# Three-layer graph convolution and gated attention on one core: early row loads moved, the last product and its relu cut into halves

**Profile.** One profiled execution on the slowest core, in us unless ns is written; L12 is line 12 of the kernel. 1 busy time (PEld: TensorE's weight loads), 2 busy tenths in 40 slices (PEclk: granted clock), 3 DMA queues, 4 the chain that ended last, 5 costly groups with the idle time before them and its releaser, 6 DMA issues.

```text
span 2269.4 us, 26791 instructions
## 1 busy us (share of the span) xinstructions
PE 2139.5 (94%) x8450; PEld 1485.6 (65%) x8450; DVE 1808.6 (80%) x2761; ACT 1643.3 (72%) x2551; POOL 583.2 (26%) x217
## 2 busy tenths in 40 slices
PE   1979999999999999999999999999999999999997
PEld 0457666776578765777657776577665776578754
DVE  5378779887788877888888878889779887788854
ACT  4378776887768876688766877588776887656674
POOL 0001470015500164002630127101370015600264
PEclk8889999999999999999999999999999999999999
DMA  9333388435873368643784338843388434740001
GB/s 270 120 117 115 104 174 194 149 103 127 172 192 117 104 156 175 162 139 109 158 182 154 131 88 184 174 155 122 99 179 186 148 102 125 172 101 1 33 17 43
DMA packets 357723, 303.86 MB, mean 134 GB/s; under 512 B 25680, under 2 KB 316624, under 8 KB 357584
## 3 DMA queue, kind: packets, MB, share of 16 engines
q1 hardware_dynamic: 326544, 256.01, 44.1%
q10 hardware_dynamic: 31040, 46.15, 7.4%
HBM read 276.89 MB, written 25.17 MB: 133 GB/s over the span
## 4 chain that ended last, share of the span: by engine, by line
PE 79%; DVE 6%; ACT 5%; DMA 5%; issue 3%; SPq 1%; POOL 0%; ACTq 0%; DVEq 0%; POOLq 0%
PE ps_z L1123 16%; PE ps_z L1015 11%; PE ps_z L1017 10%; PE ps_z L1019 10%; PE ps_z L1007 7%; PE ps_e L1107 5%; PE ps_e L1109 5%; PE ps_e L1111 5%; PE ps_e L1031 4%; ACT deg_rows L517 3%; DMA deg_rows<-in_adj_dram 2%; ACT a_hi L568 2%; DVE a_lo L804 2%; DMA stage<-in_adj_dram 1%; DVE prob L945 1%
## 5 line engine op out<-in xcount | busy, mean ns | idle before, releaser
L804 DVE TENSOR_TENSOR a_lo<-adj_t,a_hi 128x1024 fp32r<-128x1024 f32 x574 | 691.7, 1233 | 55.6 <-ACT a_hi L568 53.9
L568 ACT ACTIVATE a_hi<-adj_t 128x1024 fp32r<-128x1024 f32 x542 | 557.0, 1050 | 122.7 <-PE ps_z L1019 111.7
L1157 POOL TENSOR_TENSOR prob<-prob,adj_t 128x2048 f32<-128x2048 f32 (+1 forms) x128 | 479.2, 3743 | 253.2 <-ACT prob L681 253.2
L1123 PE MATMUL ps_z<-prob,h_norm 128*128 128x512 f32 x1024 | 460.0, 593 | 13.6 <-issue 10.4
L1015 PE MATMUL ps_z<-a_hi,xs_lo 128*128 128x512 f32 x1268 | 427.4, 418 | 33.4 <-DVE gathered L855 22.1
L1017 PE MATMUL ps_z<-a_hi,xs_hi 128*128 128x512 f32 x1268 | 395.7, 393 | 0.0
L1019 PE MATMUL ps_z<-a_lo,xs_hi 128*128 128x512 f32 x1268 | 394.2, 392 | 0.0
L1146 POOL TENSOR_TENSOR feat<-feat,bias 128x512 f32<-128x512 f32 x32 | 59.4, 1856 | 1154.7 <-DVE xs_lo L789 1154.7
L1123 PEld LDWEIGHTS ps_z<-prob,h_norm 128*128 128x128 f32 x1024 | 192.4, 189 | 219.1 <-issue 210.6
L735 DVE STREAM_TRANSPOSE adj_t<-stage 128x1024 f32<-128x1024 f32 x224 | 269.9, 1228 | 40.4 <-DMA stage<-in_adj_dram 25.9
L1015 PEld LDWEIGHTS ps_z<-a_hi,xs_lo 128*128 128x128 f32 x1268 | 229.7, 190 | 109.9 <-issue 73.7
(11 more groups left out here) (99 smaller groups left out, 2118.2 us busy)
## 6 DMA issues: line engine op xcount, KB each, us to landing
stage<-in_adj_dram SPq DMA_DIRECT2D x896, 128.0 KB, 3.6
deg_rows<-in_adj_dram SPq DMA_DIRECT2D x168, 512.0 KB, 3.8
deg_rows<-in_adj_dram ACTq DMA_DIRECT2D x56, 512.0 KB, 4.6
first<-in_adj_dram ACTq DMA_DIRECT2D x32, 256.0 KB, 13.6
first<-in_adj_dram SPq DMA_DIRECT2D x32, 256.0 KB, 14.6
x_dram<-feat SPq DMA_DIRECT2D x32, 256.0 KB, 2.4
feat<-in_x_dram SPq DMA_DIRECT2D x60, 128.0 KB, 5.1
h_dram<-h_rows SPq DMA_DIRECT2D x40, 192.0 KB, 2.1
```

Of the source, the lines that this page charges most:

```text
L568: nc.scalar.activation(a_hi[BUFFER[u]][:], half_columns(t, h), ACT.Copy).then_inc(s_hi_act, 1)
L804: nc.vector.tensor_tensor(a_lo[BUFFER[u]][:], half_columns(t, h), a_hi[BUFFER[u]][:].bitcast(F32), ALU.subtract).then_inc(s_lo, 1)
L1123: last = nc.tensor.matmul(ps_z[g], h_norm[t % 2][:], natural(prob[t % RINGC][:], g), start=t == 0, stop=t == T - 1)
L1157: nc.gpsimd.tensor_tensor(r, r, adj_t[:, t, cols], ALU.mult).then_inc(s_prob, 1)
```

**Timings so far.**

| | before |
|---|---|
| time, median of 3 runs | 2274.07 us (2265.59 to 2274.44) |
| profiled execution, own time | 2271.15 us |
| its span | 2269.4 us |
| mean granted TensorE clock, as a share of full speed | 0.984 |
| TensorE matmul busy | 2139.5 us (94%) |
| VectorE busy | 1808.6 us (80%) |
| ScalarE busy | 1643.3 us (72%) |
| GpSimd busy | 583.2 us (26%) |
| the chain of work that ended last | TensorE 79%, VectorE 6%, ScalarE 5%, DMA 5%, issue 3% |

**Reference program.**

```python
# x: (8, 2048, 128), adj: (8, 2048, 2048), about 0.4% of it nonzero, float32
deg = sum(adj, -1); dinv = (deg + 1e-6) ** -0.5
adj_norm = dinv[:, :, None] * adj * dinv[:, None, :]
h = relu(adj_norm @ x @ W1 + b1) + x
h = relu(adj_norm @ h @ W2 + b2) + h
x = adj_norm @ h @ W3 + b3 + h                       # input of the attention

h = x @ W_w.T + W_b
e = (h @ A) @ h.T;  e = e + e.T
attention = softmax(where(adj > 0, e, -9e15), axis=1) * adj
h_prime = relu(attention @ h)
coeff = concat([x, h_prime], -1) @ gate_w + gate_b
out = coeff * x + (1 - coeff) * h_prime
```

**Change tried.** For the first graph the eight early rows are loaded by SyncE into all three buffers in turn, and ScalarE sums all eight at the first unit of layer 0. For the later graphs ScalarE's early loads begin at the fifth unit instead of the first, and the sums are spread over units 8 to 31 instead of 2 to 31. The product of the attention's last tile (t = 15) is made by VectorE alone, in two halves that each serve two of the four chunks, each with its own signal; GpSimd makes 15 tiles instead of 16. ScalarE makes the relu of three chunks (the first two as soon as these chunks are gathered), VectorE of one. The first unit of the next graph waits for two chunks of ScalarE's relu only, the second unit for the rest. VectorE's late turns (the last two transposed stages that belonged to the attention) and its relu stand at the third unit of the next graph, behind the low parts of the first two units, and the first of its other turns moves from unit 2 to unit 3. At the end of the layers the transposes of the first chunk of x stand ahead of the third product with the weights.

```diff
@@ -70,23 +70,29 @@
 
 
 EARLY_ROWS = 8
-
-
-def row_buffer(d):
+EARLY_FROM = 4
+
+
+def row_buffer(b, d):
+    if b == 0:
+        return d % ROW_BUFS
     return ROW_BUFS - 1 if d < EARLY_ROWS else (d - EARLY_ROWS) % ROW_BUFS
 
 
-def row_parts_in(i, upto):
-    return [d for d in range(upto) if row_buffer(d) == i]
+def row_parts_in(b, i, upto):
+    return [d for d in range(upto) if row_buffer(b, d) == i]
 
 
 def rows_landed(b, d):
 
-    i = row_buffer(d)
-    return len(row_parts_in(i, DEG_UNITS)) * b + len(row_parts_in(i, d + 1))
-
-
-SHARED = (0, 1, 2, 3, T - 2, T - 1)
+    i = row_buffer(b, d)
+    earlier = 0 if b == 0 else len(row_parts_in(0, i, DEG_UNITS)) + len(row_parts_in(1, i, DEG_UNITS)) * (b - 1)
+    return earlier + len(row_parts_in(b, i, d + 1))
+
+
+
+SHARED = (0, 1, 2, 3, T - 2)
+POOL_PRODUCTS, DVE_PRODUCTS = T - 1, len(SHARED) + 2
 AHEAD = 7
 
 
@@ -190,7 +196,7 @@
 BIAS_AT = (2 * UL + 4, 2 * UL + 11, 2 * UL + 19, 2 * UL + 25)
 
 
-SUM_SPANS = ((0, 2, 32, 0, EARLY_ROWS), (1, 4, 32, EARLY_ROWS, 20), (2, 4, 31, 20, DEG_UNITS))
+SUM_SPANS = ((0, 8, 32, 0, EARLY_ROWS), (1, 4, 32, EARLY_ROWS, 20), (2, 4, 31, 20, DEG_UNITS))
 SUMMED_BY = {layer * UL + u: done + (upto - done) * (u - first + 1) // (end - first)
              for layer, first, end, done, upto in SUM_SPANS for u in range(first, end)}
 
@@ -200,7 +206,8 @@
 DINV_AT = 10
 ROWS_BEFORE = 2
 
-TURN_AT = (2, 5, 7, 9, 11, 13, 15, 18)
+LATE_AT = 2
+TURN_AT = (3, 5, 7, 9, 11, 13, 15, 18)
 
 
 TURNS = {t: (2 * (t - TG), 2 * (t - TG) + 1) for t in range(TG, T - 2)}
@@ -428,10 +435,10 @@
 
         def load_rows(sp, b):
 
-            for d in range(EARLY_ROWS, DEG_UNITS):
+            for d in range(0 if b == 0 else EARLY_ROWS, DEG_UNITS):
                 t, h = d // DEG_PARTS, d % DEG_PARTS
-                i = row_buffer(d)
-                used = row_parts_in(i, d)
+                i = row_buffer(b, d)
+                used = row_parts_in(b, i, d)
                 if used:
                     sp.wait_ge(s_deg, DEG_UNITS * b + used[-1] + 1)
                 sp.dma_start(deg_rows[i][:], adj[b + 1, t * P:(t + 1) * P, h * PART:(h + 1) * PART]
@@ -504,16 +511,17 @@
         def load_early(act, b, d):
 
             t, h = d // DEG_PARTS, d % DEG_PARTS
-            if b > 0 or d > 0:
-                act.wait_ge(s_deg, DEG_UNITS * b + d)
-            act.dma_start(deg_rows[row_buffer(d)][:], adj[b + 1, t * P:(t + 1) * P, h * PART:(h + 1) * PART]
-                          ).then_inc(s_rows[row_buffer(d)], 16)
+            i = row_buffer(b, d)
+            act.wait_ge(s_deg, DEG_UNITS * b + d)
+            act.dma_start(deg_rows[i][:], adj[b + 1, t * P:(t + 1) * P, h * PART:(h + 1) * PART]
+                          ).then_inc(s_rows[i], 16)
 
         def sum_rows(act, b, d):
 
             t, h = d // DEG_PARTS, d % DEG_PARTS
-            rows = deg_rows[row_buffer(d)]
-            act.wait_ge(s_rows[row_buffer(d)], 16 * rows_landed(b, d))
+            i = row_buffer(b, d)
+            rows = deg_rows[i]
+            act.wait_ge(s_rows[i], 16 * rows_landed(b, d))
             nc.scalar.activation(rows[:], rows[:], ACT.Copy,
                                  accum_out=deg_part[:, t, h:h + 1]).then_inc(s_deg, 1)
 
@@ -580,15 +588,18 @@
 
         def scalar_end(act, b):
 
-            act.wait_ge(s_pv, T * b + T)
-            for g in range(0, G, 2):
+            for g in range(G - 1):
+                if g == 0:
+                    act.wait_ge(s_pv_half, b + 1)
+                elif g == 2:
+                    act.wait_ge(s_pv, T * b + T)
                 nc.scalar.activation(tile_major(tiles(gathered, g)), by_tile(ps_z[g]), ACT.Relu).then_inc(s_rel_act, 1)
 
         def scalar_layers(act, b, end, more):
             summed = loaded = 0
             for u in range(NU):
                 layer, since = UNITS[u][0], u % UL
-                if more and summed == loaded < EARLY_ROWS:
+                if more and end and u >= EARLY_FROM and summed == loaded < EARLY_ROWS:
                     load_early(act, b, loaded)
                     loaded += 1
 
@@ -613,7 +624,7 @@
                     move_z(act, b, end, layer, 1)
                 if HI_ON_ACT[u] and made(b)[u]:
                     make_hi(act, b, end, u)
-                while more and summed < SUMMED_BY.get(u, 0):
+                while more and summed < (SUMMED_BY.get(u, 0) if end or layer > 0 else EARLY_ROWS):
                     sum_rows(act, b, summed)
                     summed += 1
             if more:
@@ -850,12 +861,12 @@
         def relu_gathered(dve, b):
 
             dve.wait_ge(s_pv, T * b + T)
-            for g in range(1, G, 2):
-                for s in range(TG):
-                    last = nc.vector.tensor_scalar(
-                        gathered[:, g * TG + s].rearrange("p (q c) -> p q c", q=Q),
-                        ps_z[g].rearrange("p (q s c) -> p s q c", q=Q, s=TG)[:, s], 0.0, None, ALU.max)
-                last.then_inc(s_rel_dve, 1)
+            g = G - 1
+            for s in range(TG):
+                last = nc.vector.tensor_scalar(
+                    gathered[:, g * TG + s].rearrange("p (q c) -> p q c", q=Q),
+                    ps_z[g].rearrange("p (q s c) -> p s q c", q=Q, s=TG)[:, s], 0.0, None, ALU.max)
+            last.then_inc(s_rel_dve, 1)
 
         def vector_end(dve, b):
             relu_gathered(dve, b)
@@ -875,10 +886,12 @@
                 if layer == 0:
                     if end and since in TURN_AT:
                         turn(dve, b, NV - len(TURN_AT) + TURN_AT.index(since))
+                    if end and since == LATE_AT:
+                        relu_gathered(dve, b - 1)
+                        for v in TURNS_LATE:
+                            turn(dve, b, v)
                     if since == 0:
                         split_x_lo(dve, b, 0, 0)
-                    if since == 1 and end:
-                        relu_gathered(dve, b - 1)
                     if 1 <= since < T:
                         split_x_lo(dve, b, 0, since)
                     if end and since in END_AT:
@@ -953,10 +966,14 @@
                 if t in SHARED:
                     nc.vector.tensor_tensor(prob[t % RINGC][:, HALF:], prob[t % RINGC][:, HALF:],
                                             adj_t[:, t, HALF:], ALU.mult).then_inc(s_prob_dve, 1)
+                if t == T - 1:
+                    for h in range(2):
+                        r = prob[t % RINGC][:].rearrange("p (q h x) -> p h q x", q=Q, h=2)[:, h]
+                        nc.vector.tensor_tensor(r, r, half_columns(t, h), ALU.mult).then_inc(s_prob_dve, 1)
 
             def turn_next(v):
                 if v % PER_J == 0:
-                    dve.wait_ge(s_prob, T * b + TG * (v // PER_J) + TG)
+                    dve.wait_ge(s_prob, POOL_PRODUCTS * b + TG * (v // PER_J) + TG)
                 turn(dve, b + 1, v)
 
 
@@ -981,10 +998,6 @@
                         turn_next(v)
                 if t not in late:
                     end_exp(t)
-            if more:
-                for v in TURNS_LATE:
-                    turn_next(v)
-
 
         def gather_unit(pe, b, end, u):
             layer, t, h = UNITS[u]
@@ -998,8 +1011,9 @@
             if u == first and layer > 0:
                 pe.wait_ge(s_zsb, CHUNKS * b + (layer - 1) * G + max(chunk_position(layer - 1, g) for g in pair) + 1)
             elif u == first and end:
-                pe.wait_ge(s_rel_act, 2 * b - 1 + h)
-                pe.wait_ge(s_rel_dve, 2 * b - 1 + h)
+                pe.wait_ge(s_rel_act, (G - 1) * (b - 1) + 2 + h)
+                if h == 1:
+                    pe.wait_ge(s_rel_dve, b)
             if t in NATIVE[layer]:
                 if layer == 0:
                     pe.wait_ge(s_turned, NV * b + PER_J * (t // TG) + PER_J)
@@ -1036,8 +1050,8 @@
 
             t0, t1 = GROUPS[i]
             if i == 0:
-                pe.wait_ge(s_rel_act, 2 * b + 2)
-                pe.wait_ge(s_rel_dve, 2 * b + 2)
+                pe.wait_ge(s_rel_act, (G - 1) * (b + 1))
+                pe.wait_ge(s_rel_dve, b + 1)
                 pe.wait_ge(s_top, 2 * T * b + 2 * T)
             if i >= G:
                 pe.wait_ge(s_diff, NG * b + i - G + 1)
@@ -1071,8 +1085,8 @@
                     last = nc.tensor.transpose(ps_z[g][:, s * P:(s + 1) * P], feat[:, g * TG + s], ident)
                 last.then_inc(s_xt, 1)
 
+            transpose_x(0)
             weight_z(pe, b, end, L - 1, 2)
-            transpose_x(0)
             weight_z(pe, b, end, L - 1, 3)
             for g in range(G):
                 if g + 1 < G:
@@ -1115,13 +1129,18 @@
             def gather(t):
                 if t == 0:
                     pe.wait_ge(s_hrc, NG * b + NG)
-                pe.wait_ge(s_prob, T * b + t + 1)
+                if t < T - 1:
+                    pe.wait_ge(s_prob, POOL_PRODUCTS * b + t + 1)
                 if t in SHARED:
-                    pe.wait_ge(s_prob_dve, len(SHARED) * b + SHARED.index(t) + 1)
```

(9 more changed lines are left out.)

**Forecast.** The prediction took TensorE, busy for 94% of the span, as the bound; gains lie in its gaps and slow-clock stretches. 13 + 34 - 10 + 5 + 2 = 44 us gave about 2230 us, range 2214 to 2251.

**After the run.** The kernel now needs 1.2% less time.

The changed kernel takes 2244.3 us (median of 4 runs, 2241.48 to 2249.02) against 2271.78 us for the kernel before in the same comparison (median of 4, 2265.59 to 2274.44): ratio 0.9884, 95% interval 0.9862 to 0.9906, or 27.5 us less. The profiled execution took 2242.56 us, its span 2240.8 us; granted clock 0.992, TensorE matmul busy 2131.8 us (95%), VectorE 1796.8 (80%), ScalarE 1646.7 (73%), GpSimd 564.4 (25%).

What follows compares the result with a forecast made beforehand.

Steps and rivals of the forecast that it cites:

- First graph, forecast 13 us: First graph: TensorE's 14.15 us idle behind ScalarE's serial row sums goes, with rows on SyncE's queue and three buffers; 13 us won.
- The gap between the last scores and the next graph's first unit, forecast 34 us: Seven passages from attention to next graph: TensorE's waits for the last product and for relu, 33.7 us, should nearly vanish.
- What is given back, forecast 10 us: Passages: VectorE, busy throughout, gains only some 3 us where TensorE gains 4.7; 1.5 us per passage lost again, 10 us.
- Late turns that delay the loads: Passages: late turns delay last stage loads and VectorE's low parts, each losing 7 us; about 2310 us; slower had chance 0.02.
- The clock, forecast 5 us: Behind the gap in each passage: granted clock of 0.82 should rise, up to 1.7 us per passage; 5 us counted.
- the transposes, forecast 2 us: End of the layers: transposes of x's first chunk, swapped ahead of the third product, worth perhaps 2 us.

**Why the prediction was right, and what it sized wrongly.**

- **Cause of the measured 27.5 us.** The first graph is the largest part: TensorE no longer idles 14.15 us behind seven serial row sums, and the product and the four matmuls after it run at the full clock (1.00 in the product, 0.50 before), 2.6 us less. Between two traces that is 16.7 us at the first graph's first scores; by the runs' times the kernel with that part alone took 2254.81 us against 2267.29 us, 12.5 us less. That leaves some 15 us for everything else; the two measured gains have intervals of 4 to 5 us to either side. How the 15 us divide is known from single traces only: the passages between graphs, which were to bring the larger part, win 37.5 us at TensorE's gap and give 31.4 us back, 6 us net (9.5 us against the trace with the first graph's part alone); the end of the program gives 2.3 us. The rest of the trace's difference, some 4.6 us, lies in the opening of the program, which the diff does not touch (last section).

- **First graph, forecast 13 us, right.** Eight rows through three buffers took until 105.4 us with that part alone, where the forecast said about 108 us, before TensorE wanted the move of z. What the forecast left out was the slow matmuls behind the gap: the first product with the weights took 2.08 us and takes 1.05, the four matmuls behind it (eight records) 5.17 us and now 3.60.

- **The gap between the last scores and the next graph's first unit, forecast 34 us, right.** Measured 37.5 us. VectorE alone makes both halves of the last product in 2.34 us; before, its one half took 2.86 us beside GpSimd's, which ran from 613.66 to 616.02 us. VectorE's half, begun at 614.25, ended at 617.11, about one lone half (1.21 us) after GpSimd's end. The Trainium skill, "SBUF — State Buffer", section "Who interferes with whom", says that a VectorE instruction with two SBUF inputs contends with a GpSimd instruction that reads SBUF, and calls the contention an exclusive lock; the trace agrees.

- **What is given back, forecast 10 us, measured 31.4 us: this is the term that was mis-sized.** The forecast said that per passage TensorE gains 4.7 us and VectorE some 3, among them the 2.19 us that VectorE waited for the load of its late turn (a turn is VectorE's transpose of a loaded stage), and gave back the difference. But the wait belonged mostly to the DMA: over the seven passages VectorE's waits for stages fell only from 17.4 to 13.8 us and now stand at the next two turns. Counted from the last scores, the turns of the 26th to 29th stage start 1.5 to 1.6 us sooner (mean of six passages), while TensorE's first unit comes 5.7 us sooner. From 10 to 30 us after the last scores the DMA moves 227 to 236 GB/s in both kernels, stages, x and rows together, and the last stage lands only 2.1 us sooner than before. TensorE's own idle time used to hide the wait; now VectorE meets it (1.77 us in one passage) at a turn that stands ahead of the fifth unit's low part, with TensorE already running. With a quarter of the stage bytes the kernel took 2226.24 us, and the stretch from the first unit to the first product with the weights fell from 53.5 to 50.7 us; with the turns' work gone as well it took 2209.67 us and 48.4 us, which is what the stretch was before (48.6). With the turns' work gone and the full loads it stayed at 52.6 us: VectorE's turns are the second limit and show only once the first is lifted. Whether it is the stages' own bytes or the room they leave for x and the rows, these runs do not separate.

- **Late turns that delay the loads, the forecast's case for a slower kernel, may be a part of this.** The late turns are the two that the change moves behind the low parts of the next graph's first two units. It starts the first of them 11.1 us after the last scores instead of 8.0, and the load into the buffer that this turn frees is issued 1.3 us later. VectorE's waits for that load are 6.3 of the 13.8 us. No run put the late turns back, so their share stays open.

- **The order of the other turns was no way out.** With the eight turns of layer 0 moved behind the eighth unit the kernel took 2241.01 us, 0.9885 of the kernel before in that comparison, and the changed kernel has 0.9884: a turn that comes later frees its stage buffer later, so the next load lands later. In the last passage, with no early rows to load, the same move did shorten the stretch, from 49.9 to 47.95 us.

- **The later start of the early rows is at most a small part of the gain.** With it undone the kernel took 2245.32 us, 0.9898 (0.9882 to 0.9913) of the kernel before against 0.9884 (0.9862 to 0.9906), which shows no difference. It does relieve the DMA: VectorE's waits for stages are 13.8 us with it, 30.5 us without. The stretch is 6.7 us shorter in sum with it, but the time behind the stretch 3.6 us longer. The Trainium skill, "Trainium Kernel Development and Optimization", section "Key Constraints", says that DMAs from the queues of SyncE and ScalarE run on the same 16 engines and interleave; the trace agrees: rows issued by ScalarE lengthen the waits for stages issued by SyncE.

- **The clock, forecast 5 us, and the transposes, forecast 2 us.** The granted clock of the stretch was 0.96 to 0.97 in each of six passages before; now it is 1.00 in four, and 0.97 and 0.94 in the other two. None of that became time, since TensorE then waited for low parts (28.8 us, 0.5 before). The transposes moved ahead of the third product cut the waits for z by 3.4 us where the early wait of the first graph is left out (19.6 less 14.2 us, against 2.0), but the time behind the stretch did not fall: 812.6 us against 811.8. Only in the two runs with the turns moved or the early rows undone was it clearly lower (808.8 and 808.9 us).

- **The time came out inside the range because the range was wide.** The passages with clock and transposes were to bring 31 us of the 44 forecast (34 - 10 + 5 + 2) and brought 6 to 10 in the traces; the first graph made up for at most 4 us of that. The mechanism of both gaps was right, and that something would be given back was foreseen; that a gain overestimated by 16.5 us still lay inside the range is luck, not a sign that the sum was right.

**What to carry to other kernels.**

When a gap of the bounding engine is closed, look at what ran during it: transfers at full rate and a second engine that was catching up can set a floor, and then the wait moves while the end stays. Read it by the DMA share and by the second engine's queue in the stretch behind the gap, and price the give-back by the landing of the last load that the stretch needs, not by busy time alone. Loads and sums that run one after the other through one buffer, ahead of the same engine's next duty, are the cheap case: here more buffers and another queue took all 14 us away.

**What the hardware showed that was not expected.**

The opening of the program ran at different granted clocks in kernels whose opening is the same: in the stretches 55 to 70 and 70 to 86 us the clock was 0.73 and 0.83 before, 0.73 and 0.84 with the first graph's part alone, and 0.83 and 1.00 in the changed kernel, where 1.00 is 2.4 GHz and the others are means of stretches at 1.2 and at 2.4 GHz, behind an idle wait of some 15 us for xs_full. Among the seven profiled kernels with the new first graph its first scores came between 223.5 and 228.2 us; the three latest (226.1 to 228.2 us) are those whose clock was 0.83 to 0.94 from 70 to 86 us, and the other four had 1.00. So up to 4.6 us of a single trace's difference can lie there, and the 16.7 us above are taken from the two traces with the same clock in it.
